# A four-layer conditioned transformer kernel: new order of all engines' work in the first two blocks

## The chip, the cores and the metric

The kernel runs on the 8 cores of one Trainium2 chip. Each core takes 2 of the 16 sequences and runs the same program; the cores don't talk to each other. The metric is the time of the slowest core in device microseconds, and the figure for the kernel before is the median of 3 runs.

A core has five engines that matter here: TensorE (PE, matmuls; its weight loads are shown as PEld), VectorE (DVE), ScalarE (ACT), GpSimd (POOL) and SyncE (SP), which only issues the loads and stores. Each engine executes its instructions in the order written and waits for semaphores that the others raise.

## The reference

Four blocks in a row on x of shape (16, 128, 128), with a condition vector per sequence. The first two are the ones that the change touches.

- Block 0: a layer norm whose gain and bias come from the condition, self attention with 16 heads of size 8, an output projection, a residual, and a second norm with the same gain and bias: `h2 + h1`.
- Block 1: graph attention. `self_feat = [v, q] @ W_self.T`; for each of 2 directions, queries of all 128 positions against keys of the first 20, with a bias and a mask from an adjacency tensor with 11 labels; `v + relu(...)`.
- Block 2: norm, one projection to queries, keys, values (16 heads of size 64) and a gated feed-forward part, rotary embedding, attention, output projections, residual.
- Block 3: RMS norm with scale and shift from the condition, for which the condition is rounded to 8 bits and a weight of 256 x 128 to three values:

```
scale = 1.0 / clip(mean(abs(w)), EPS_Q)
wq = clip(round(w * scale), -1.0, 1.0) / scale      # "ternary weights"
emb = cq @ wq + b_proj
```

These ternary weights depend only on inputs. They are needed at the very end, and they are computed in the middle of blocks 0 and 1.

## The kernel before, in words

Everything is written out by hand: `build` (the kernel's one large function) has one function per engine, in each of which small functions are defined and then called in the order in which the engine is to run them. That list of calls is the whole schedule; there is no planner. `b` is the sequence (0 or 1), and most steps stand once for each.

The names that matter, with the engine they run on:

- Block 0: `scores_by_chunk`, `last_scores` (PE) make scores; `maxima`, `shifts` (DVE) their row maxima; `maxima_t` (PE) and `maxima_s` (ACT) turn them; `scores_t` (PE) makes shifted scores, `exps` (ACT) exponentials, `values` (PE) the products with V, `values_s` (ACT) a copy, `values_t` (PE) a transpose. `attended_sums`, `attended` (DVE) divide; `attended_t` (PE), `attended_s` (ACT), `attended` (PE) project. `summed1`, `moments1`, `variance1`, `gained`, `normalised` (DVE) with `offset1`, `deviation1` (POOL) are the residual and the second norm, which ends in the tile X1. `last_scores` is the last row group of sequence 1; it waits for a maximum because of its PSUM bank.
- Block 1: `input_t` (PE), `input_s` (ACT) turn X1; `row_sums`, `rows_not_zero` (DVE); `features` (PE), `features_s` (ACT); `keys`, `queries`, `graph_values` (PE) with their copies `keys_s`, `queries_s` (ACT); `block_keys` (one half on DVE, one on POOL); `graph_scores` (PE); `affinity`, `affinity_max`, `shifted` (DVE and POOL); `graph_exps` (ACT); `graph_t`, `graph_s`, `weighted` (PE, ACT, PE); `graph_sums` to `graph_result` (DVE) end in X2.
- Block 2 begins with `moments2`, `variance2`, `centred` (DVE) and `deviation2` (POOL), `units_t` (PE) and `units` (ACT), which writes uTh and uT2.
- The condition's work: `gain_rows`, `condition_rows` (PE) and their copies to SBUF (`gain_rows_s`, `condition_rows_s`, ACT: the "row copies"), `labels` (ACT, converts the adjacency), `load_exp` (ACT, brings in the table for exponentials), `selector0` and `selector2` (ACT, expand small 0/1 tables), `condition_sums` (PE and DVE), `condition_scaled`, `condition_rounded`, `weights_scaled`, `weights_rounded` (DVE, the rounded condition and the ternary weights), `condition_t`, `final_gains`, `final_rows` (PE) with `condition_s`, `final_rows_s` (ACT) and `final_gains` (DVE).
- `high(n)` (ACT) and `low(n)` (POOL) split one sixth of block 2's weight, 128 x 512, into two parts; `low(n)` waits for `high(n)`.
- `busy(n, bank)` (PE) runs n fillers: matmuls of 128 x 512 on a constant tile, whose result nobody reads. `FILL` names their numbers.

In the kernel before, DVE computes the ternary weights (lines 933 to 944) after the first half of the norm of sequence 1 (`variance1(1)`) and before its second half (`gained(1)`, `normalised(1)`). On PE, `final_gains()` stands directly before `graph_scores(0, 0)` and waits for the last of these DVE steps:

```
            graph_values(0)
            final_gains()
            graph_scores(0, 0)
            graph_scores(0, 1)
            input_t(1)
```

DMA: SP issues all loads at the start in one list and the two stores at the end.

## Time and profile before

| | |
|---|---|
| median of 3 runs | 122.54 us (121.87 to 123.12) |
| profiled execution, its own time | 122.55 us |
| span of its slowest core (core 7) | 120.7 us |
| spans of the 8 cores | 117.9 to 120.7 us |
| PE busy | 97.9 us, 81% of the span |
| PE weight loads | 74.1 us, 61% |
| DVE busy | 71.0 us, 59% |
| ACT busy | 53.5 us, 44% |
| POOL busy | 31.0 us, 26% |

Read it so: the span is the time from the first to the last instruction of one core; the time of a run lies 1.85 us above it. No engine is busy all the time, so the chain of waits matters more than the sums. The granted clock in the profile is TensorE's: 1.00 is 2.4 GHz and 0.50 is 1.2 GHz. "L1044" is line 1044 of the kernel.

### The profile page before, as it was taken

The numbers are of one execution on the slowest core, as the hardware profiler recorded it, in microseconds if no ns is written. First come the engines' busy times: TensorE is split into PE (matmuls) and PEld (weight loads), VectorE is DVE, ScalarE is ACT, GpSimd is POOL, SyncE is SP. The second block draws the span as 40 slices with busy tenths as digits, with TensorE's granted clock in tenths as the row PEclk, the third lists the DMA queues.
The fourth block names the chain that finished last, engine by engine and source line by source line (L and its number), as shares of the span: only waits on it lengthen the run. The fifth ranks groups of instructions, "written<-read, shape, count | busy, mean of one in ns | idle before, by whom it ended". The sixth has DMA issues, their size and how long they took to land.

```text
span 120.7 us, 2008 instructions; the slowest of 8 cores (117.9 to 120.7 us)
## 1 busy us (share of the span) xinstructions
PE 97.9 (81%) x719; PEld 74.1 (61%) x719; DVE 71.0 (59%) x262; ACT 53.5 (44%) x109; POOL 31.0 (26%) x56
## 2 busy tenths in 40 slices
PE   5549988898929909899766999899994799999930
PEld 2227856553519507698624956586694699999830
DVE  0421569566469595921872674499699656355432
ACT  4123476767614500355417115766894172332110
POOL 6405300230560650630624251326400000000110
PEclk9999999999995555556999558999999999999995
DMA  4789999400000000000000000000000000000001
GB/s 76 145 293 401 301 321 365 139 0 0 5 3 3 0 0 0 0 0 0 0 0 0 5 0 0 0 0 0 11 0 0 0 0 5 0 0 0 5 0 43
DMA packets 2030, 6.40 MB, mean 53 GB/s; under 512 B 226, under 2 KB 868, under 8 KB 1764
## 3 DMA queue, kind: packets, MB, share of 16 engines
q1 hardware_dynamic: 2020, 6.27, 16.9%
q8 instruction: 6, 0.10, 0.3%
q14 instruction: 4, 0.03, 0.1%
HBM read 6.14 MB, written 0.13 MB: 52 GB/s over the span
## 4 chain that ended last, share of the span: by engine, by line
PE 56%; DVE 13%; issue 12%; DMA 6%; POOL 5%; ACT 4%; SPq 1%; POOLq 1%; DVEq 0%
DMA w_sb<-in_w 6%; PE bank L382 4%; PE bank L701 4%; PE bank L681 4%; PE bank L351 4%; PE bank L638 3%; PE bank L625 3%; PE bank L621 3%; PE bank L567 3%; PE bank L547 2%; PE bank L622 2%; PE bank L355 2%; PE bank L529 2%; PE bank L725 2%; PE bank L719 2%
## 5 line engine op out<-in xcount | busy, mean ns | idle before, releaser
L351 PE MATMUL bank<-warm 128*128 128x512 bf16 x44 | 14.1, 439 | 1.3 <-POOL warm L1672 1.3
L1712 POOL TENSOR_TENSOR w2l<-w2raw,w2h 128x512 fp32r<-128x512 f32 x6 | 7.7, 1287 | 8.1 <-ACT w2h L1460 8.1
L1567 ACT ACTIVATE P<-P 128x512 f32<-128x512 f32 x8 | 4.9, 630 | 9.8 <-DVE P L1218 9.8
L1757 POOL TENSOR_TENSOR rs<-ms,neg_half 128x1 f32<-128x1 f32 x2 | 1.2, 582 | 31.0 <-DVE ms L1244 31.0
L1747 POOL TENSOR_TENSOR qkt<-rcos,rsin 128x256 f32<-128x256 f32 x8 | 6.2, 771 | 10.3 <-DVE rsin L1173 10.3
L351 PEld LDWEIGHTS bank<-warm 128*128 128x128 bf16 x44 | 4.2, 108 | 6.7 <-issue 3.3
L382 PE MATMUL bank<-ut,w_sb 128*128 128x256 f32 x16 | 6.5, 574 | 1.8 <-DMA w_sb<-in_w 1.8
L681 PE MATMUL bank<-qkT 64*128 64x128 f32 x64 | 6.0, 304 | 2.3 <-DVE ffT L1213 1.8
L701 PE MATMUL bank<-V,P 128*128 128x65 f32 x64 | 7.6, 273 | 0.0
L701 PEld LDWEIGHTS bank<-V,P 128*128 128x128 f32 x64 | 7.5, 192 | 0.0
L1218 DVE TENSOR_TENSOR P<-bank,mask_sb 128x512 f32<-128x512 f32 x8 | 5.2, 686 | 3.8 <-PE bank L684 3.8
L900 DVE SCALAR_TENSOR_TENSOR pack<-bank,early_sb,rnd 128x256 fp32r<-128x256 f32 x8 | 3.8, 484 | 5.9 <-ACT rnd L1423 5.9
L1189 DVE CUSTOM_DVE_ANT_0 junk<-bank,mask_sb 128x128 f32<-128x128 f32 x32 | 7.2, 287 | 0.0
L1544 ACT ACTIVATE qkT<-bank 128x512 f32<-128x512 f32 x8 | 4.8, 596 | 5.0 <-PE bank L638 4.8
L1539 ACT ACTIVATE qkt<-bank 128x512 f32<-128x512 f32 x8 | 4.7, 598 | 5.0 <-PE bank L625 4.8
L681 PEld LDWEIGHTS bank<-qkT 64*128 64x128 f32 x64 | 5.1, 187 | 2.9 <-issue 2.7
L382 PEld LDWEIGHTS bank<-ut,w_sb 128*128 128x128 f32 x16 | 4.7, 306 | 3.4 <-DMA w_sb<-in_w 2.5
L621 PE MATMUL bank<-w2h,uTh 128*128 128x512 f32 x12 | 6.3, 521 | 0.4 <-ACT uTh L1533 0.4
L1423 ACT ACTIVATE rnd<-bank,part_b,early_sb 128x256 fp32r<-128x256 f32 x8 | 4.3, 563 | 4.8 <-PE bank L382 4.8
L962 DVE TENSOR_REDUCE m<-bank 128x4 f32<-128x512 f32 x8 | 5.1, 683 | 2.2 <-PE bank L392 2.2
L1166 DVE TENSOR_TENSOR rcos<-qkt,cst_sb 128x256 f32<-128x256 f32 x8 | 3.3, 418 | 4.2 <-ACT qkt L1539 4.2
L625 PE MATMUL bank<-w2h,uTl 128*128 128x512 f32 x12 | 5.4, 450 | 0.4 <-DVE uTl L1146 0.3
(225 smaller groups left out, 243.0 us busy)
## 6 DMA issues: line engine op xcount, KB each, us to landing
w2raw<-in_w SPq DMA_DIRECT2D x1, 1536.0 KB, 12.9
w_rest_sb<-in_w_rest SPq DMA_DIRECT2D x1, 1280.0 KB, 16.7
w_sb<-in_w SPq DMA_DIRECT2D x1, 576.0 KB, 6.7
w_sb<-in_w SPq DMA_DIRECT2D x1, 528.0 KB, 13.4
bc_sb<-in_bc SPq DMA_DIRECT2D x1, 454.0 KB, 7.4
adj_sb<-in_adj SPq DMA_DIRECT2D x1, 440.0 KB, 9.3
wc_sb<-in_wc SPq DMA_DIRECT2D x1, 320.0 KB, 8.1
cst_sb<-in_cst_d SPq DMA_DIRECT2D x1, 270.0 KB, 7.6
```

The lines of the kernel that those rows point to most:

```text
L351: pe.matmul(bank[into][:, :], warm[:, 0:P], warm[:, :], start=True, stop=True)
L382: pe.matmul(qk_bank(n, c)[:, 0:NB * S], w0c("qk"[n])[:, c * P:(c + 1) * P], ut[:, :, :].rearrange("p b s -> p (b s)"), start=True, stop=Tr ...
L621: pe.matmul(dst[:, :], uTh[:, b, :], w2h[:, cs], start=True, stop=False)
L625: last = pe.matmul(dst[:, :], uTl[:, b, :], w2h[:, cs], start=False, stop=True)
L681: pe.matmul(st_bank(b, 2 * p + h // 64)[:, c * S:(c + 1) * S], qkT[h:h + 64, b, 1, 4 * p + c, :], qkT[h:h + 64, b, 0, 4 * p + c, :], start ...
L701: last = pe.matmul(pv_bank(b, r)[:, c * (HD2 + 1):(c + 1) * (HD2 + 1)], P2[:, b, r, c * S:(c + 1) * S], V2[:, b, 2 * (c0 + c) + half, :], ...
L962: dve.tensor_reduce(m0[:, b, r, :], bank[S0_BANK[b][r]][:, :].rearrange("p (c k) -> p c k", c=NC0), AX, ALU.max).then_inc(a_max, 1)
L1189: dve.tensor_tensor_reduce(junk[:, n % 2, c, :], bank[RG_BANK[b][r]][:, c * S:(c + 1) * S], mask_sb[:, 0, b, :], 1.0, -3e38, ALU.add, ALU. ...
L1218: dve.tensor_tensor(P2[:, b, r, :].rearrange("p (h q) -> p h q", h=G), st_bank(b, r)[:, :].rearrange("p (h q) -> p h q", h=G), mask_sb[:, ...
L1567: act.activation(P2[:, b, r, :], P2[:, b, r, :], ACT.Exp).then_inc(c_P, 1)
L1712: pool.tensor_tensor(w2l[:, cs], w2raw[:, cs], w2h[:, cs].bitcast(F32), ALU.subtract).then_inc(s_w2l, 1)
L1747: pool.tensor_tensor(qkt[:, b, j, :].rearrange("p (h d) -> p h d", d=HD2)[:, :, 0:ROT], rcos[:, b, j % 2, :, :], rsin[:, b, j % 2, :, :], ...
```

## The change

The orders of calls on PE, DVE, ACT and POOL in blocks 0 and 1 are rewritten, one copy moves from ACT to POOL, one set of sums moves to another PSUM bank, and the numbers and places of fillers change. No arithmetic is added or removed, and SP's list of DMAs stays as it is.

- DVE: `condition_sums` goes ahead of `attended_sums(0)`. `attended_sums(1)`, `attended(1)` go ahead of `normalised(0)`. The whole norm of sequence 1 (`summed1(1)` to `rows_not_zero(1)`) goes ahead of the ternary weights, which now come after `shifted(0)` and `block_keys(1)`. `final_gains` goes behind `graph_sums(0)`.
- PE: `last_scores` goes ahead of `scores_t(0, ...)`; `condition_sums` goes ahead of `values_t(0)`; `attended_t(1)`, `attended(1)` go around `input_t(0)`; `final_gains`, `final_rows`, `condition_t` go far back; of the fillers, 6 before `maxima_t(0)`, 1 and 1 and 1 among the exponentials and 3 before `values_t(0)` go, 3 before `scores_by_chunk(1, ...)`, 2 after `values_t(1)` and three times 2 in block 1 come, and 3 before `values_t(1)` become 2.
- ACT: `labels` and `load_exp(0)` go ahead of the row copies; all `high(n)` go earlier; `selector2` goes from before `graph_exps(1, 0)` to directly before `units(0)`; `selector0` is gone, and POOL makes that tile.
- POOL: it makes `sel0`; `low(1)` and `low(2)` go ahead of `offset1(0)`.

```diff
-FILL = {"units": 1, "maxima": 6, "exps": 1, "copies": 3, "graph_exps": 8, "rotated_last": 3, "rotated": 4, "second_units": 2,
+FILL = {"units": 1, "rows": 3, "copies": 2, "graph": 2, "graph_exps": 8, "rotated_last": 3, "rotated": 4, "second_units": 2,
...
-        VT_BANK, V0_BANK, SUM_BANK = [4, 1], 6, 2
+        VT_BANK, V0_BANK = [4, 1], 6
+        SUMS = bank[0][:, 384:384 + 20]
...
                 pe.wait_ge(s_silu, 1)
-                pe.wait_ge(a_P, 6)
...
@@ PE
             condition_rows()
+            busy(FILL["rows"], 1)
             for c in range(NC0):
                 scores_by_chunk(1, range(G - 1), c, 2)
-            busy(FILL["maxima"], 0)
             maxima_t(0)
+            last_scores()
             for c in range(NC0):
                 scores_t(0, c)
-            busy(FILL["exps"], 0)
-            last_scores()
             values(0, 0)
-            busy(1, 0)
             values(0, 1)
-            busy(1, 0)
             maxima_t(1)
             values(0, 2)
             for c in range(NC0):
                 scores_t(1, c)
             values(0, 3)
-            busy(FILL["copies"], 7)
+            condition_sums()
             values_t(0)
             values(1, 0)
             attended_t(0)
             values(1, 1)
-            condition_sums()
+            attended(0)
             values(1, 2)
-            attended(0)
             values(1, 3)
             busy(FILL["copies"], 7)
             values_t(1)
-
+            busy(FILL["copies"], 3)
+            attended_t(1)
             input_t(0)
+            attended(1)
+            busy(FILL["graph"], 3)
             features(0)
-            attended_t(1)
+            busy(FILL["graph"], 3)
             keys(0)
-            attended(1)
-            condition_t()
             queries(0)
             graph_values(0)
-            final_gains()
+            input_t(1)
+            busy(FILL["graph"], 3)
             graph_scores(0, 0)
             graph_scores(0, 1)
-            input_t(1)
             features(1)
             keys(1)
             queries(1)
-            final_rows()
+            condition_t()
             graph_t(0, 0)
             graph_t(0, 1)
             graph_scores(1, 0)
             graph_values(1)
+            final_gains()
             weighted(0, 0)
             weighted(0, 1)
             graph_t(1, 0)
             graph_scores(1, 1)
+            final_rows()
             busy(FILL["graph_exps"], 2)
@@ DVE
             edge_counts()
+            condition_sums()
             attended_sums(0)
             attended(0)
             edge_values()
...
             gained(0)
+            attended_sums(1)
+            attended(1)
             normalised(0)
             row_sums(0)
             rows_not_zero(0)
-            attended_sums(1)
-            attended(1)
-            condition_sums()
-            condition_scaled()
-            edge_offsets()
-            condition_rounded()
-
-            graph_residual(0)
             summed1(1)
             moments1(1)
             variance1(1)
-            block_keys(0)
-            projected_values(0)
-            weights_scaled()
-            weights_rounded()
             gained(1)
+            edge_offsets()
+            graph_residual(0)
             normalised(1)
             row_sums(1)
             rows_not_zero(1)
+            block_keys(0)
+            projected_values(0)
+            condition_scaled()
             affinity(0, 0)
             affinity_max(0, 0)
-            final_gains()
+            condition_rounded()
             affinity(0, 1)
             affinity_max(0, 1)
+            graph_residual(1)
             shifted(0)
-            graph_residual(1)
+            weights_scaled()
             block_keys(1)
+            weights_rounded()
             affinity(1, 0)
             affinity_max(1, 0)
             projected_values(1)
             graph_sums(0)
+            final_gains()
@@ ACT
-            selector0()
+            labels()
+            load_exp(0)
             gain_rows_s()
             condition_rows_s()
-            load_exp(0)
             weights_abs()
+            high(0)
             maxima_s(0)
-            labels()
+            condition_abs()
+            high(1)
             exps(0, 0)
             exps(0, 1)
+            maxima_s(1)
             exps(0, 2)
             exps(0, 3)
-            maxima_s(1)
-            condition_abs()
+            high(2)
+            values_s(0)
             exps(1, 0)
-            values_s(0)
             exps(1, 1)
             exps(1, 2)
             attended_s(0)
             exps(1, 3)
-            high(0)
             values_s(1)
-            high(1)
+            high(3)
+            attended_s(1)
 
             input_s(0)
             features_s(0)
-            high(2)
-            attended_s(1)
             keys_s(0)
+            queries_s(0)
+            input_s(1)
+            high(4)
+            features_s(1)
             condition_s()
-            queries_s(0)
-            high(3)
-            input_s(1)
-            features_s(1)
             graph_exps(0, 0)
             keys_s(1)
             queries_s(1)
             graph_exps(0, 1)
             graph_s(0, 0)
+            graph_s(0, 1)
+            graph_exps(1, 0)
+            high(5)
             final_rows_s()
-            graph_s(0, 1)
-            high(4)
+            graph_exps(1, 1)
             selector2()
-            graph_exps(1, 0)
-            graph_exps(1, 1)
-            high(5)
 
             units(0)
@@ POOL
+            pool.tensor_copy(sel0[:, :, :], cst("sel4").unsqueeze(2).to_broadcast([P, NC0, P])).then_inc(s_selB, 1)
+
             pool.wait_ge(s_lab, 1)
...
             low(0)
+            low(1)
+            low(2)
             offset1(0)
             deviation1(0)
-            low(1)
             offset1(1)
             deviation1(1)
 
             block_keys(0)
-            low(2)
             shifted(0)
             low(3)
             block_keys(1)
```

## Rows read from the trace of the kernel before

**Rows 1.** The page: busy time of each engine, and of the cores' spans the slowest.

```profile
PE 97.9 (81%) x719; PEld 74.1 (61%) x719; DVE 71.0 (59%) x262; ACT 53.5 (44%) x109; POOL 31.0 (26%) x56
core 7: 120.7 us, clock 0.875
```

**Rows 2.** Chain of work that ended last (start us, us, what), blocks 0 and 1.

```profile
34.11 1.24 DVE X L1044
...
41.02 0.97 PE bank L536 x2
...
42.77 1.25 DVE wq L935
...
45.46 0.99 PE bank L589 x4
46.45 2.34 PE bank L547 x4
...
53.15 1.71 PE bank L355 x8
```

**Rows 3.** The same chain, from the end of block 1 on.

```profile
57.29 1.29 PE bank L567 x12
...
64.00 0.35 ACT uTh L1533
...
66.06 1.92 PE bank L567 x12
...
87.55 1.98 PE bank L629 x16
```

**Rows 4.** PE and DVE timelines (start us, us, engine line, [idle before <-releaser]).

```profile
35.40 0.33 PE L504 MATMUL bank<-early_sb,X 128*128 128x128 f32 x1 [1.79 <-DVE X L1044]
...
45.46 0.99 PE L589 MATMUL bank<-cqT,wq 128*128 128x2 f32 x4 [3.48 <-DVE wq L944]
...
24.43 0.69 DVE L962 TENSOR_REDUCE m<-bank 128x4 f32<-128x512 f32 x1 [1.75 <-PE bank L392]
...
31.98 0.29 DVE L1023 TENSOR_TENSOR h<-bank,xb 128x128 f32<-128x128 f32 x1 [1.40 <-PE bank L486]
```

**Rows 5.** DVE timeline: the same two forms of instruction, short and long.

```profile
45.61 0.35 DVE L1044 SCALAR_TENSOR_TENSOR X<-tn,rs,hb 128x128 f32<-128x128 f32 x1
...
62.23 0.35 DVE L1141 TENSOR_SCALAR xn<-X,mv,rs 128x128 f32<-128x128 f32 x1
...
71.58 0.67 DVE L1141 TENSOR_SCALAR xn<-X,mv,rs 128x128 f32<-128x128 f32 x1 [0.52 <-POOL rs L1743]
```

**Rows 6.** POOL timeline: what ran beside the long ones, and the last `low`.

```profile
33.93 1.26 POOL L1712 TENSOR_TENSOR w2l<-w2raw,w2h 128x512 fp32r<-128x512 f32 x1
...
64.08 1.27 POOL L1712 TENSOR_TENSOR w2l<-w2raw,w2h 128x512 fp32r<-128x512 f32 x1 [1.95 <-ACT w2h L1460]
...
71.45 0.72 POOL L1747 TENSOR_TENSOR qkt<-rcos,rsin 128x256 f32<-128x256 f32 x1
```

**Rows 7.** ACT timeline: `selector2` and `high(5)`.

```profile
57.28 1.07 ACT L1434 ACTIVATE sel<-cst_sb 128x1024 bf16<-128x1024 f32 x1
...
63.39 0.61 ACT L1460 ACTIVATE w2h<-w2raw 128x512 fp32r<-128x512 f32 x1
```

**Rows 8.** Stretches of core 7: length, busy us (count) PE PEld DVE ACT POOL, granted clock, DMA.

```profile
36.00:42.00 6.00, 5.84 (x22) 4.79 (x22) 4.27 (x21) 2.94 (x11) 1.68 (x4) 0.50 0.00 1
...
45.00:56.00 11.00, 10.18 (x40) 8.90 (x41) 5.56 (x15) 3.15 (x11) 2.96 (x3) 0.50 0.00 0
...
66.00:73.00 7.00, 7.00 (x27) 5.30 (x26) 4.34 (x15) 1.34 (x3) 2.38 (x4) 0.54 0.01 2
```

**Rows 9.** The same view, one microsecond: first core 2, then core 7.

```profile
36.00:37.00 1.00, 0.17 (x1) 0.14 (x1) 0.97 (x2) 0.00 (x0) 0.63 (x1) 1.00 0.02 8
...
36.00:37.00 1.00, 0.86 (x4) 0.90 (x5) 0.93 (x5) 0.04 (x1) 0.00 (x0) 0.50 0.00 0
```

**Rows 10.** The page's DMA issues (size, us to landing).

```profile
w2raw<-in_w SPq DMA_DIRECT2D x1, 1536.0 KB, 12.9
```

More of the change, by code:

```diff
@@ L491, in condition_sums @@
                 pe.wait_ge(s_silu, 1)
-                pe.wait_ge(a_P, 6)
                 for n in range(2):
-                    pe.matmul(bank[SUM_BANK][:, n * NB:(n + 1) * NB], wcc("sb")[:, n * D:(n + 1) * D],
+                    pe.matmul(SUMS[:, n * NB:(n + 1) * NB], wcc("sb")[:, n * D:(n + 1) * D],
                               siluT[:, :], start=True, stop=True)
@@ L497, in condition_sums @@
                 pe.wait_ge(s_q, 1)
-                pe.matmul(bank[SUM_BANK][:, 16:17], onesP[:, :], wq_s[:, 0:1], start=True, stop=True)\
+                pe.matmul(SUMS[:, 16:17], onesP[:, :], wq_s[:, 0:1], start=True, stop=True)\
                     .then_inc(s_sums, 1)
@@ L976, in condition_sums @@
                 dve.wait_ge(s_sums, 1)
-                dve.tensor_scalar(one_s[:, :], bank[SUM_BANK][:, 0:NB], col("cond_b")[:, 0:1], 1.0, ALU.add, ALU.add)\
+                dve.tensor_scalar(one_s[:, :], SUMS[:, 0:NB], col("cond_b")[:, 0:1], 1.0, ALU.add, ALU.add)\
                     .then_inc(s_AB2, 1)
@@ L982, in condition_sums @@
                 dve.wait_ge(s_AB2, 2)
-                dve.scalar_tensor_tensor(out=AB2T[:, 1, :], in0=bank[SUM_BANK][:, NB:2 * NB], scalar=col("cond_b")[:, 1:2],
+                dve.scalar_tensor_tensor(out=AB2T[:, 1, :], in0=SUMS[:, NB:2 * NB], scalar=col("cond_b")[:, 1:2],
                                          in1=gln2[:, :], op0=ALU.add, op1=ALU.add).then_inc(s_AB2, 1)
-                dve.tensor_scalar(wq_s[:, 1:2], bank[SUM_BANK][:, 16:17], 1.0 / (2 * D * D), EPS, ALU.mult, ALU.max)\
+                dve.tensor_scalar(wq_s[:, 1:2], SUMS[:, 16:17], 1.0 / (2 * D * D), EPS, ALU.mult, ALU.max)\
                     .then_inc(s_q, 1)
@@ L1425, in remainders @@
                         .then_inc(a_rnd, 1)
-            def selector0():
-                act.wait_ge(d_cst, 16)
-                act.activation(sel0[:, :, :], cst("sel4").unsqueeze(2).to_broadcast([P, NC0, P]), ACT.Copy).then_inc(s_selB, 1)
             def selector2():
```

## The prediction

> **What bounds the kernel now.** I read the page first [rows 1]: PE is busy for 81% of the span and no other engine for over 59%, but a share says nothing of a stage, so I went to the chain of waits. In blocks 0 and 1 the chain changes engines at nearly every step [rows 2]. Two places stand out in the timelines [rows 4]. PE is idle for 1.79 us before it may turn X1 of sequence 0, and for 3.48 us before `final_gains`, which waits for the last step of the ternary weights on DVE. Behind that wait stand both `graph_scores(0, ...)` and all of sequence 1. The ternary weights stand on DVE ahead of the second half of sequence 1's norm, so X1 of sequence 1 is made at 45.61 [rows 5]. None of this is work that the scores need: the chain runs through it because of the order alone.
>
> The second thing to see is TensorE's clock. It is 0.50 from 36 to 42 and from 45 to 56, after the idle 1.79 us, and 0.54 from 66 to 73 [rows 8]. The same 12 `weighted` matmuls take 1.29 us at the full level and 1.92 at the low one [rows 3]. Sixteen matmuls of 128 columns at the full level take 1.98, or 0.124 each [rows 3].
>
> **The change, step by step.** I laid the new order out by hand: an instruction starts when the one before it on its engine and its releaser are done, at the rows' durations, with 0.03 to 0.06 between engines. Its checkpoints are these.
>
> (1) To the end of X1(0): from 35.35 [rows 2] to about 33.85, so -1.5. `last_scores` ahead of `scores_t(0)` starts the last maximum, now at 24.43 after 1.75 us of waiting [rows 4], at about 22.7. The shifted scores of sequence 1 gain only 0.2, since `maxima_s(1)` between the exponentials now waits for `values(0, 1)`. `attended(0)` ahead of two `values`, and `condition_sums` out of their middle, let h1(0) come at 31.0 instead of 31.98 [rows 4]. The rest is the DVE instruction at 34.11: it took 1.24 us there [rows 2] and 0.35 for the other sequence [rows 5]. While it ran, POOL had a `low` from 33.93 to 35.19 [rows 6]. With `low(1)` and `low(2)` done by 28, that stall goes (-0.9). Against it, `attended_sums(1)` and `attended(1)` now stand ahead of `normalised(0)` and wait for `values_t(1)`: +0.7. On DVE, `condition_sums` (six small instructions, about 1.0) ahead of `attended_sums(0)` costs 0.4; both are in the 33.85.
>
> (2) From X1(0) to the end of both `graph_scores(0, ...)`: now 35.35 to 48.79 [rows 2], 13.4 us; then about 33.85 to 39.85, 6.0, so -7.4. The wait and the matmuls of `final_gains` go from here: 41.99 to 46.45, -4.5 [rows 2]. Features, keys, queries, graph values and scores take 7.2 us now, at the low level; at the full level, by 0.124 for each 128 columns and in proportion for longer ones, 3.9: -3.3. Three pairs of fillers at 0.21 each (512 columns at 2.4 GHz) come in, partly under waits, and `attended(1)` was in this stretch before too. X1 of sequence 1 comes at 36.9 instead of 45.96, so `input_t(1)` no longer waits.
>
> (3) From there to the end of `weighted(0, 1)`: now 48.79 to 58.58 [rows 2, 3], 9.8; then 39.85 to 47.3, 7.4, so -2.3. `final_rows` (1.71 [rows 2]) leaves, the rest runs at the full level, and two waits of about 0.6 come: ACT has `condition_s`, which waits for `condition_t`, ahead of `graph_exps(0, 0)` and `keys_s(1)`. The ternary weights, now between `shifted(0)` and `affinity(1, 0)`, end at 45.3, just before PE reaches `final_gains` at 45.5; if they came later, all of `weighted` would wait for them.
>
> (4) From there to xn of block 2: now 58.58 to 62.58 (its start at 62.23 and 0.35 [rows 5]), then 47.3 to 52.4, so +1.1. The small `final_gains` on DVE behind `graph_sums(0)` adds 0.5, less 0.3 of a short stall that goes. The rest is a new collision. POOL runs `low(5)` directly behind `deviation2(0)`. Now it waits there for `high(5)` and starts only at 64.08 [rows 6]; `high(5)` will be done long before, so `low(5)` (1.27) will start in the same moment in which `centred(0)` is released. For the price I look at a `centred` that did meet POOL: 0.67 instead of 0.35 [rows 5], ended when POOL's 71.45 to 72.17 was over [rows 6]. The bounds are 0 and 1.0; I take 0.95, as both instances [rows 2, 5] ended just after POOL. The Trainium skill says the same of the mechanism ("SBUF — State Buffer", section "Who interferes with whom"): a DVE instruction in a two-port mode, or with two SBUF inputs, and a GpSimd instruction that reads SBUF lock each other out entirely, whichever starts first. By that rule the whole `low(5)` is paid; if it did not hold for `centred`, step (4) would be about +0.15 and the time 1.0 lower.
>
> (5) From xn to uTh: now 62.58 to 64.00 [rows 3], then 52.4 to 54.3: +0.5. `high(5)` (0.61) leaves the place before `units(0)`, but `selector2` (1.07) comes there [rows 7], behind an exponential that waits for DVE.
>
> The rest is unchanged in order. Sum: -1.5 - 7.4 - 2.3 + 1.1 + 0.5 = **-9.6 us** if the clock is full from 16 to the wait at xn.
>
> At nothing I cost: `labels` and the table load ahead of the row copies (they put `scores_by_chunk(1)` 0.2 later, under DVE's maxima of sequence 0; 0.2 without that cover); `sel0` on POOL (one input of 512 columns; POOL's nearest rows are 0.72 for 256 and 1.27 for 512 with two inputs [rows 6]; needed only at 22, with all inputs there by 13); `high(0)` and `high(1)` early, under the wait for scores. `high(0)` needs w2raw, issued at 5.6 and landed 12.9 later [rows 10], at 18.5, against 20.3; a landing 1 us late would reach `maxima_s(0)`. SP's queue is as before. The bank for the sums takes a wait on exponentials away and adds none.
>
> **The clock's part.** Most fillers among the exponentials go, and in my layout PE keeps gaps: about 0.65 at 23.2 and at 25, 0.7 at 29.2, 0.6 at 42.2 and 0.7 at 43.3. The cores do not change level at the same moment: from 36 to 37 core 2, with PE nearly idle, still has 1.00 where core 7 has 0.50 [rows 9]. So the same gaps can meet one core and spare another. The metric is the slowest of eight, and I expect the full level to fail on some core in one of these stretches. The price of one such loss at 44: one `graph_scores(1, 0)`, `graph_values`, `final_gains` and `weighted` take 1.17 + 0.97 + 0.99 + 1.92 = 5.05 at the low level [rows 2, 3] and about 2.85 at the full one: 2.2 us. So -9.6 + 2.2 = -7.4. The profiled execution took 122.55 with a span of 120.7 [rows 1], 1.85 around it; it is at the median of the runs, 122.54. **122.5 - 7.4 = 115.1 us.**
>
> **The rivals.**
> - A, the clock holds on all cores up to xn: 122.5 - 9.6 = 112.9. For it: PE's gaps stay under 0.8 each. Against it: the number of cores. Chance 0.22.
> - B, the level is lost at about 30 and, as now, stays low to 56: then (2) gives only -4.5 and the extra fillers cost at 0.43 each (512 columns at 1.2 GHz), +1.3; (3) -0.5; (1) -0.5. With (4) and (5) -2.6 to -4; in the middle 119. For it: the three fillers before `values_t(0)` go, and the gap at 29.2 follows. Chance 0.15.
> - C, slower than before. Ahead of `units_t(0)` stand `final_rows` and eight fillers; at the low level they are 1.71 + 8 x 0.43 = 5.1 us. They decide once PE reaches them later than 62.6 - 5.1 = 57.5. With the low level from 26 on, `weighted` ends at 57, transposes and scores at 58.7, `units_t` can start at 63.9 instead of 62.6; with the first projections at the low level too (+1) the time is 124.5. For it: the fillers stand there as before, and `final_rows` is new. Against it: now the clock is back at 57 after dense work from 46. Chance 0.06.
> - D, the gain is not there because the wait moves: `weights_rounded` late, so that `final_gains` holds `weighted` up, and DVE is the bound at both sequences. DVE is busy 59% [rows 1], and in 36 to 42 for 4.27 of 6 us [rows 8], with work from both sequences then closer together. Worth 2 to 9 us; about 121.9 if all of it. Chance 0.07.
>
> **How the numbers follow.** The forecast has 0.50. Its own range, with 0 to 1 for `low(5)` and one or two losses of the clock, is 113.5 to 117.5. The range for 8 in 10 reaches to A below and into B above: 111.8 to 119.0. About 1% is what a measurement of this kernel can tell from no change. Faster by over 1%: 0.50 + 0.22 + 0.15 and a part of D, together 0.89; within 1%: 0.05; slower: 0.06.
>
> **What would show it.** (1) X1(0) ends at 33.9 and its instruction takes 0.35. (2) PE no longer waits before `graph_scores(0, 0)`; both end at 40 on a core with a full clock. (3) No wait at `final_gains`. (4) `centred(0)` takes over 1 us beside a `low`. (5) `selector2` stands between the exponential and uTh. The clock: at least one core of eight, likely the slowest, shows 0.50 somewhere between 30 and 51. The prediction is wrong if X1(1) is not ready by 40, if the clock is low over all of blocks 0 and 1, or if the fillers before `units_t(0)` end after xn.

## The result and the profile after

The changed kernel takes 123.08 us (median of 20 runs, 122.07 to 127.13); the kernel before takes 122.16 (median of 20, 121.03 to 124.26). The ratio is 1.0094, interval 1.0055 to 1.0133: slower by about 0.9%, where 115.1 us was forecast. The profiled execution took 123.02 us. The ratios here leave out runs in which one die stood out or whose time lay over 1.5% above the kernel's fastest; as the second kind can be the very effect studied, the median of all runs or a count of core spans stands beside a ratio that rests on few.

First the page, here that of core 5, which is as long as core 0: busy time of each engine and the granted clock in 40 slices:

```profile
PE 100.0 (82%) x717; PEld 75.7 (62%) x717; DVE 72.5 (60%) x262; ACT 52.8 (44%) x108; POOL 31.3 (26%) x57
PEclk9976999555569999555799999999985555999998
```

And of the list of cores (span, mean granted clock) the two slowest and the fastest:

```profile
core 0: 121.2 us, clock 0.828
...
core 2: 115.1 us, clock 0.882
...
core 5: 121.2 us, clock 0.828
```

The busy times are those of before to about 2 us [rows 1], so the work is the same. But core 2, with the same program, is 6.1 us shorter than core 0, and the line of clock tenths goes down to 5 three times: around 28, 54 and 97 us. The third one had no counterpart before.

The timelines of core 0 (start us, us, engine, line, instruction, idle before and its releaser), PE, DVE, ACT and POOL together:

```profile
25.07 0.65 PE L465 MATMUL bank<-P,V 128*32 128x128 f32 x8 [0.85 <-ACT P L1463]
...
41.56 1.31 PE L547 MATMUL bank<-kbd,qT 128*128 128x320 f32 x4 [0.56 <-DVE kbd L1066]
45.74 0.22 PE L574 MATMUL bank<-early_sb,cq 2*128 2x2 f32 x1 [0.80 <-DVE cq L927]
...
51.11 0.85 PE L589 MATMUL bank<-cqT,wq 128*128 128x2 f32 x4
51.82 2.79 PE L567 MATMUL bank<-VW,exT 120*128 120x54 f32 x12
...
60.19 0.27 PE L596 MATMUL bank<-early_sb,xn 128*128 128x128 f32 x1
...
88.12 0.49 PE L681 MATMUL bank<-qkT 64*128 64x128 f32 x4 [1.75 <-DVE ffT L1212]
...
36.01 0.34 DVE L1043 SCALAR_TENSOR_TENSOR X<-tn,rs,hb 128x128 f32<-128x128 f32 x1
39.32 0.34 DVE L1043 SCALAR_TENSOR_TENSOR X<-tn,rs,hb 128x128 f32<-128x128 f32 x1
...
44.45 1.24 DVE L927 TENSOR_TENSOR cq<-cq,condR 2x128 f32<-2x128 f32 x1
...
58.28 1.21 DVE L1140 TENSOR_SCALAR xn<-X,mv,rs 128x128 f32<-128x128 f32 x1
...
60.30 1.04 ACT L1427 ACTIVATE sel<-cst_sb 128x1024 bf16<-128x1024 f32 x1
61.25 0.44 ACT L1526 ACTIVATE uTh<-bank,AB2T 128x128 fp32r<-128x128 f32 x1
...
44.23 1.31 POOL L1706 TENSOR_TENSOR w2l<-w2raw,w2h 128x512 fp32r<-128x512 f32 x1
...
58.14 1.27 POOL L1706 TENSOR_TENSOR w2l<-w2raw,w2h 128x512 fp32r<-128x512 f32 x1
```

What the change was made of is there. `final_gains` (L589) has no wait in front of it any more, where 3.48 us stood [rows 4]; both X1 (L1043) take 0.34, and the second is ready at 39.66 instead of 45.96 [rows 5]. Two DVE instructions (L927 and L1140) lie beside a `low` of POOL and are long. And PE waits 1.75 us for `ffT`, the gated product in block 2, before the first second-block scores (`scores2_pair(0, 0)`).

That wait is nothing new. Core 7 of before has it in its timeline, as long:

```profile
93.68 0.49 PE L681 MATMUL bank<-qkT 64*128 64x128 f32 x4 [1.76 <-DVE ffT L1213]
```

What is new is what follows. Stretches of core 0 (length, busy us and count of PE, PEld, DVE, ACT, POOL, granted clock, DMA share, GB/s):

```profile
25.00:35.00 10.00, 9.77 (x98) 6.20 (x99) 3.69 (x15) 4.96 (x11) 2.46 (x4) 0.50 0.01 2
36.00:46.00 10.00, 8.33 (x50) 6.29 (x50) 8.82 (x25) 3.61 (x13) 4.05 (x6) 1.00 0.00 1
49.00:59.00 10.00, 10.00 (x36) 8.12 (x37) 6.30 (x20) 1.59 (x3) 3.52 (x5) 0.50 0.00 0
60.00:86.00 26.00, 24.24 (x164) 17.19 (x163) 19.13 (x109) 18.55 (x33) 7.96 (x12) 1.00 0.01 2
90.00:103.00 13.00, 12.52 (x81) 11.53 (x81) 4.74 (x10) 3.96 (x7) 0.00 (x0) 0.50 0.01 1
```

And the last of these stretches on core 2:

```profile
90.00:103.00 13.00, 12.50 (x143) 11.88 (x143) 7.14 (x16) 5.71 (x11) 0.00 (x0) 1.00 0.01 1
```

In the same 13 us both PEs are as busy, 12.5 us, but core 0 gets 81 matmuls done and core 2 143. Here the busy share hides everything and the count tells it. Seven of the eight cores drop to 0.50 at 88.0 to 89.8, 1.3 to 1.7 us behind the end of the wait, and are back at 101.7 to 103.5. Core 7 of before, in the stretch behind its wait, did this:

```profile
94.00:107.00 13.00, 12.48 (x153) 11.40 (x148) 6.64 (x16) 4.56 (x8) 0.00 (x0) 1.00 0.01 1
```

The span confirms it over all runs: of the 160 core spans of the 20 runs, 73 lie at 113 to 117 us and 87 at 119 to 125, and every run has at least one of the second kind. The metric is the slowest core, so the second kind is what is measured. These spans come with a mean clock alone; that the long ones are long by the late loss is read from the profiled run.

### The profile page after: what moved, and what is told of

Same layout as the page of the kernel before. It is cut to its first block, busy times and chain, and to the rows that moved or that the text cites. A ratio compares the mean times of both kernels' runs of the same rounds, so it can differ in the third digit from the quotient of the medians.

```text
span 121.2 us, 2003 instructions; the slowest of 8 cores (115.1 to 121.2 us)
## 1 busy us (share of the span) xinstructions
PE 100.0 (82%) x717; PEld 75.7 (62%) x717; DVE 72.5 (60%) x262; ACT 52.8 (44%) x108; POOL 31.3 (26%) x57
## 4 chain that ended last, share of the span: by engine, by line
PE 46%; DVE 20%; DMA 11%; issue 10%; SPq 4%; ACT 4%; POOL 2%; POOLq 1%; DVEq 0%
DMA w2raw<-in_w 11%; PE bank L681 6%; PE bank L701 6%; PE bank L465 3%; PE bank L719 3%; PE bank L638 3%; PE bank L567 2%; PE bank L625 2%; PE bank L621 2%; PE bank L547 2%; PE bank L725 2%; PE bank L629 2%; PE bank L453 2%; DVE xn L1140 2%; PE bank L622 2%
## 5 line engine op out<-in xcount | busy, mean ns | idle before, releaser
L681 PE MATMUL bank<-qkT 64*128 64x128 f32 x64 | 8.4, 390 | 2.1 <-DVE ffT L1212 1.8
L701 PE MATMUL bank<-V,P 128*128 128x65 f32 x64 | 9.3, 308 | 0.0
L701 PEld LDWEIGHTS bank<-V,P 128*128 128x128 f32 x64 | 9.1, 227 | 0.0
L681 PEld LDWEIGHTS bank<-qkT 64*128 64x128 f32 x64 | 7.0, 256 | 3.2 <-issue 2.7
L383 PE MATMUL bank<-ut,w_sb 128*128 128x256 f32 x16 | 5.4, 498 | 1.6 <-DMA w_sb<-in_w 1.6
L621 PE MATMUL bank<-w2h,uTh 128*128 128x512 f32 x12 | 5.4, 452 | 0.8 <-ACT uTh L1526 0.8
L465 PE MATMUL bank<-P,V 128*32 128x128 f32 x64 | 4.8, 421 | 1.5 <-ACT P L1463 1.5
L1224 DVE RECIPROCAL rc<-bank 128x4 f32<-128x4 f32 x8 | 1.5, 182 | 7.7 <-PE bank L701 7.7
L383 PEld LDWEIGHTS bank<-ut,w_sb 128*128 128x128 f32 x16 | 4.0, 260 | 2.7 <-DMA w_sb<-in_w 2.0
L1172 DVE TENSOR_TENSOR rsin<-qkt,cst_sb 128x128 f32<-128x128 f32 x16 | 5.5, 382 | 0.0
```

The lines of the kernel that those rows point to most:

```text
L383: pe.matmul(qk_bank(n, c)[:, 0:NB * S], w0c("qk"[n])[:, c * P:(c + 1) * P], ut[:, :, :].rearrange("p b s -> p (b s)"), start=True, stop=Tr ...
L465: last = pe.matmul(bank[VT_BANK[b]][c * VW0:(c + 1) * VW0, r * S:(r + 1) * S], V0[:, b, G * r + c, :], P0[:, b, r, c * S:(c + 1) * S], sta ...
L621: pe.matmul(dst[:, :], uTh[:, b, :], w2h[:, cs], start=True, stop=False)
L681: pe.matmul(st_bank(b, 2 * p + h // 64)[:, c * S:(c + 1) * S], qkT[h:h + 64, b, 1, 4 * p + c, :], qkT[h:h + 64, b, 0, 4 * p + c, :], start ...
L701: last = pe.matmul(pv_bank(b, r)[:, c * (HD2 + 1):(c + 1) * (HD2 + 1)], P2[:, b, r, c * S:(c + 1) * S], V2[:, b, 2 * (c0 + c) + half, :], ...
L1172: last = dve.tensor_tensor(rsin[:, b, j % 2, :, x1:x1 + ROT // 2], src[:, :, x0:x0 + ROT // 2], cst("sin")[:, x1:x1 + ROT // 2].unsqueeze( ...
```

## The experiments

### Is it the wait at 88 us?

**a_late** adds fillers to after, **b_late** the same to before:

```diff
             project(1, 7)
+            busy(6, 3)
             scores2_pair(0, 0)
```

> The changed kernel with six more fillers on TensorE where it waits 1.75 us for VectorE's gated product, before scores2_pair(0, 0). Theory 1: the reorder gains about 6 us in blocks 0 and 1, and a new loss of the clock after that wait (0.50 for some 13.7 us on seven of eight cores, none on core 2, which had 115.1 us) takes them back. Then all cores stay at 1.00 there, spans are 113.5 to 116, and the time is 116 to 117.5 us (ratio to before about 0.955). Theory 2: the reorder gains nothing that lasts, the low clock is only where the loss shows: the time stays at 122 to 123.5. Theory 3: the level is lost there anyway, with or without fillers, as the rest of the stretch is thin: 121 to 123, clock 0.50 after the wait.

> The kernel before with the same six fillers in the same place. Theory 1: it does not lose the clock there on any core, so the fillers change nothing: 0.995 to 1.005. Theory 2 (the fillers help by themselves, wherever the reorder stands): faster by as much as in the changed kernel. If they were too many for the wait, both would be slower by up to 0.3 us.

a_late: 118.34 us, ratio 0.9670 (0.9647 to 0.9693). b_late: 122.14, ratio 1.0007 (0.9975 to 1.0038). All 48 core spans of a_late lie at 113.5 to 116.8; the upper group is gone. So the first theory held, with a time 0.8 us above its range. Core 0 of a_late, its wait and the same stretch:

```profile
88.73 0.49 PE L681 MATMUL bank<-qkT 64*128 64x128 f32 x4 [0.46 <-DVE ffT L1212]
```

```profile
90.00:103.00 13.00, 12.48 (x144) 11.40 (x142) 7.45 (x16) 5.09 (x9) 0.00 (x0) 1.00 0.00 1
```

The fillers cut PE's wait to 0.46 us and do not delay `scores2_pair(0, 0)`: it starts 26.9 us behind uTh with them and without them (88.73 - 61.87 and 88.12 - 61.25). So what the open wait cost is the clock behind it, 1.0094 - 0.967 = 4.2% or 5.2 us (4.7 by the medians). And in the kernel before, filling the same wait is worth nothing: there the level never fell on any of the eight profiled cores.

### Is it where the wait lies? Moving it alone

**a_delay** leaves the wait open and puts 8 more fillers ahead of it in block 2, **b_delay** 10 more in before:

```diff
-            busy(FILL["rotated_last"], 0)
+            busy(FILL["rotated_last"] + 8, 0)
             turn(0, 0)
```

```diff
-            busy(FILL["second_units"], 0)
+            busy(FILL["second_units"] + 10, 0)
             turn(0, 2)
```

> The changed kernel, without the late fillers, but with 8 more fillers at the start of block 2 (before turn(0, 0)). The late wait of TensorE stays as it is, unfilled; it only comes up to 1.7 us later. Theory 1a (whether the level is lost at that wait depends on where the wait lies in time from the last change of the level): core 2, whose wait began 29.0 us after its clock came back and not 27.4, kept the clock; with the delay the other cores get there too, so most cores keep 1.00 after the wait, and the kernel with added work is faster than the changed one: 118.5 to 120.5 us. Rival 1b (the wait itself, its length and what is around it, is enough for the loss): all is as in the changed kernel, plus the fillers: 123.5 to 125.

> The kernel before with 10 more fillers ahead of turn(0, 2), so that TensorE's late wait (91.9 to 93.7 us, unfilled) comes about 1.9 us later. In the kernel before the wait began 18.6 us after the clock came back and the level held on all cores. Theory 1a (position decides): moved by some 1.9 us this wait too can lose the level, on most cores: 0.50 for over 10 us behind it, and 128 to 131 us. Rival 1b (position is nothing, the changed kernel loses the level for another reason): only the fillers are paid, 123.5 to 124.5 us, and the clock holds at the wait.

a_delay: in the profiled run no core loses the level behind the wait, which is as long as ever (core 0: 1.75 us, to 89.49), and the spans are 116.0 to 118.5. That is shorter than 121.2 with eight matmuls more. Over its 7 runs 7 of 56 core spans are above 119, against 87 of 160 without the delay. But those 7 are spread over 5 of the 7 runs, so the median is 124.06, above the kernel before; the ratio of 0.9878 (0.9815 to 0.9941) rests on the two other runs and says nothing of the metric. The long spans have become rarer per core, not rare enough for a slowest of eight.

b_delay: 127.17 us, ratio 1.0481 (1.04 to 1.0563, three of seven runs), for 2.1 us of fillers at most. Its profiled run has cores with and without the late loss. Core 0, which lost the level at 93.6, its wait in the timeline and then the stretch behind it:

```profile
92.04 0.49 PE L681 MATMUL bank<-qkT 64*128 64x128 f32 x4 [1.76 <-DVE ffT L1213]
```

```profile
94.00:107.00 13.00, 12.63 (x82) 11.63 (x82) 4.66 (x10) 3.96 (x7) 0.00 (x0) 0.50 0.01 1
```

Core 3 of the same run, which did not, in the same two views:

```profile
91.98 0.49 PE L681 MATMUL bank<-qkT 64*128 64x128 f32 x4 [1.75 <-DVE ffT L1213]
```

```profile
94.00:107.00 13.00, 12.64 (x144) 12.01 (x145) 7.02 (x16) 5.84 (x11) 0.00 (x0) 1.00 0.01 1
```

The same instruction stream and the same wait, 0.06 us apart counted from each core's start, and the spans are 125.0 and 119.0. From uTh to the end of the span it is 64.1 us on core 0 and 58.1 on core 3. (Of this run cores 0 to 5 are read; cores 6 and 7 were granted 0.81 where the others had 1.00.) So a loss of this kind can be made in the old kernel too, by moving its harmless wait. Neither the length of the wait nor its distance from the last return of the level tells the two cases apart: here it began 20.4 to 21.2 us after the return on the three cores that lost the level and 20.1 to 20.4 on the three (3, 4 and 5) that kept it; in before 18.6 to 20.3 (all kept), in after 27.3 to 27.6 (seven lost) and 29.0 (core 2, kept). What is shown is that moving the wait, with more matmuls ahead of it, changes how many cores lose the level, once down and once up, and that cores of one run differ; by which rule stays open.

### What else does the clock take? Blocks 0 and 1

**a_block0** puts into after the eight fillers in block 0 that answer to some of those taken out. **a_late_hold** has these, the six late ones, and seven more in block 1:

First the eight:

```diff
+            busy(2, 0)
             values(0, 0)
+            busy(1, 0)
             values(0, 1)
             maxima_t(1)
+            busy(3, 3)
             values(0, 2)
...
             values(1, 0)
+            busy(2, 7)
             attended_t(0)
```

The seven of a_late_hold in block 1:

```diff
+            busy(3, 1)
             condition_t()
             graph_t(0, 0)
+            busy(2, 1)
             graph_t(0, 1)
+            busy(2, 1)
             graph_scores(1, 0)
```

> The changed kernel with 8 fillers in block 0 alone: 2 before values(0, 0), 1 before values(0, 1), 3 behind maxima_t(1), 2 before attended_t(0). The changed kernel has 12 fewer than before in these places, and lost the clock between 21.5 and 25 us on all cores, where the kernel before held it to 34 to 38. Theory: the missing fillers are the cause. Then most cores hold 1.00 past 30, or have it back at 28, and xn comes 3 us or more earlier than in the changed kernel. Rival: the level falls there anyway, since the copies of maxima stand between the exponentials; then xn comes at 58 as before. The time is open, since the late wait moves with it: 116 to 118 if it holds, 120 to 123 if not.

> The changed kernel with the six late fillers and 15 more in the gaps of blocks 0 and 1: 2 before values(0, 0), 1 before values(0, 1), 3 behind maxima_t(1), 2 before attended_t(0), 3 before condition_t, 2 before graph_t(0, 1), 2 before graph_scores(1, 0). Theory 1: with the gaps filled the clock holds from 15 us on, the losses at 24 and at 48 us go, and the blocks run as in the hand layout of the prediction: xn at 52 to 53, spans 109 to 112, time 111 to 113.5. Rival: the fillers fill waits that are sometimes shorter than they are and cost their own 15 x 0.21 = 3.2 us, while the clock holds only in part: 114 to 118, no better than with the late ones alone.

In the profiled run of a_block0 five of eight cores keep the full level from 15 us at the latest to over 42; the other three lose it at 23.3 to 27.4, for 3.4 us instead of ten to fourteen. X1(0) ends at 31.2 to 34.6 on the five, against 34.9 to 36.5 on the cores of after. That fillers in these gaps hold the level up is shown. They do not all stand where the old ones stood, so that the missing old ones let it fall is likely and not shown one by one. The time says less: 115.7 to 121.74 over 7 runs with a median of 120.67; 21 of 56 core spans lie at 116.6 to 119.9, against 110.0 to 115.8 for the rest. The late wait is still open, and its loss would make such a second group, but in the profiled run no core lost the level there, so this isn't shown. No ratio could be given.

a_late_hold: 117.08 us, ratio 0.9537 (0.9495 to 0.958), 1.3% below a_late. That is less than the early level should give, and 3.6 us above what was expected. On core 6 it is full from 16 to 57 us, and then this comes in the timeline:

```profile
54.25 1.20 DVE L1147 TENSOR_SCALAR xn<-X,mv,rs 128x128 f32<-128x128 f32 x1
...
55.51 0.33 PE L596 MATMUL bank<-early_sb,xn 128*128 128x128 f32 x1 [1.18 <-DVE xn L1147]
```

The stretch behind it:

```profile
57.00:67.00 10.00, 9.21 (x30) 7.19 (x31) 4.63 (x16) 3.23 (x8) 2.38 (x4) 0.50 0.01 2
```

PE, now early, waits 1.18 us for the blocked `centred`, and all eight cores lose the level there for 7 to 10 us. A stall of 0.86 us on DVE was passed on as up to 3.5 us of low clock: from uTh to the end of the span it is 57.4 us (56.3 to 57.4 on the eight cores), against 53.9 on core 1 of a_hold_lock below, where no core loses the level here. In the profiled run of a_block0 both kinds stand side by side: its three cores on which PE waits 1.18 us at this place lose the level and need 56.5 to 56.6 us from uTh on, its five cores without that wait keep it and need 53.9.

### What does the collision at `centred` cost?

**a_late_lock** holds `low(5)` back until xn is there, and moves `selector2` ahead of the exponentials of sequence 1:

```diff
             graph_s(0, 1)
+            selector2()
             graph_exps(1, 0)
             graph_exps(1, 1)
-            selector2()
...
             deviation2(0)
+            pool.wait_ge(c_xn, 1)
             low(5)
```

> The changed kernel with the six late fillers, low(5) waiting for centred(0), and selector2 ahead of graph_exps(1, 0) again. Theory 1 (the steps 4 and 5 of the prediction hold): centred(0) takes 0.35 instead of 1.21 us, and uTh comes up to 1.5 us earlier, so the time is 1.0 to 1.5 us below the run with the late fillers alone. Rival: units_t(0) then waits for the eight fillers before it, which ended at 59.5 in the changed kernel, after xn: 0 to 0.4 us of gain from the first and about 1.0 from the second at most.

117.09 us, ratio 0.9565 (0.9541 to 0.9588), 1.1% below a_late, or 1.25 us. Core 0:

```profile
58.22 0.35 DVE L1140 TENSOR_SCALAR xn<-X,mv,rs 128x128 f32<-128x128 f32 x1
59.38 0.44 ACT L1526 ACTIVATE uTh<-bank,AB2T 128x128 fp32r<-128x128 f32 x1
```

With POOL held off, the same instruction takes 0.35 instead of 1.21 on all cores, and uTh starts 1.16 us behind the start of xn instead of 2.97 in after (2.96 in a_late). That is what steps (4) and (5) of the prediction said, measured together, as the run has both changes. Not every core gets all of it: on the slowest, core 7, uTh starts 2.24 behind the start of xn, because PE reaches `units_t(0)` only at 61.25, 1.5 us after the end of xn, behind the eight fillers. That is the rival of the expectation, on part of the cores.

### All of it together, and without the late fillers

**a_hold_lock** is a_late_hold with the edits of a_late_lock. **a_hold_lock_nolate** is the same without `busy(6, 3)`.

> All together: the changed kernel with the late fillers, the 15 fillers in blocks 0 and 1, low(5) waiting for centred(0), and selector2 ahead of graph_exps(1, 0). Theory: the two gains add, as they lie in different stretches: 117.1 with the fillers less 1.2 to 1.7 from steps 4 and 5, so 115.4 to 115.9. Rival: with the clock held, units_t(0) waits for the eight fillers before it, and half of the second gain is lost: 116.3 to 117.

> The fastest kernel so far (changed kernel, 15 fillers in blocks 0 and 1, low(5) behind centred(0), selector2 early) without the six late fillers. In it the clock held from 15 us on on most cores. Theory 1a: the level can now be lost at the unfilled late wait on some cores and not on others, as the wait is no longer tied to an earlier change of the level; spans fall into two groups 5 to 7 us apart, and the slowest core makes the time 116 to 119. Rival: the late fillers are only needed where the level was lost before: 0.915 as with them.

a_hold_lock: 113.2 us (111.2 to 118.73), ratio 0.9154 (0.9078 to 0.923) on three of its six runs, the fastest kernel of the study. It is 2.2 us below the range that was expected from adding the two gains. They do more than add: without the wait at `centred` none of the eight cores loses the level there, as all do in a_late_hold. On core 1 (span 107.8) the level is full from 13.8 to 106.0, here two stretches of it:

```profile
16.00:30.00 14.00, 12.32 (x177) 7.69 (x174) 11.34 (x28) 10.52 (x23) 5.68 (x4) 1.00 0.60 211
30.00:45.00 15.00, 12.85 (x88) 8.57 (x88) 12.57 (x36) 7.01 (x23) 6.23 (x10) 1.00 0.01 2
```

Its timeline, `centred` and the late wait:

```profile
52.72 0.35 DVE L1147 TENSOR_SCALAR xn<-X,mv,rs 128x128 f32<-128x128 f32 x1
...
80.76 0.49 PE L681 MATMUL bank<-qkT 64*128 64x128 f32 x4 [0.46 <-DVE ffT L1219]
```

a_hold_lock_nolate: ratio 0.955 (0.946 to 0.9641), on three of its six runs; median 119.93. In its profiled run five cores lose the level at 80.9 to 81.7 and have spans of 112.7 to 113.4; the other three keep it and have 108.8 to 111.1. The five are those whose level had not fallen once before, the three had lost it at 22.8 to 23.3 and got it back. Core 0:

```profile
82.00:95.00 13.00, 12.73 (x82) 11.17 (x80) 5.07 (x10) 3.95 (x7) 0.00 (x0) 0.50 0.01 1
```

Again 82 matmuls in 13 us. Six fillers (1.3 us of matmuls, by the 0.21 each of the prediction, inside a wait) are worth 4% by the ratios here as they were in a_late, and nothing in the kernel before.

### How much is the ternary move?

**b_tern** makes that part of the change alone in before: `weights_scaled`, `weights_rounded`, `final_gains` (PE and DVE), `final_rows` and `final_rows_s` go where they stand in after. **b_tern_late** is the same with `busy(6, 3)` in the late wait. **a_tern_back** is a_late with this part, `condition_scaled`, `condition_rounded`, `condition_t` and `condition_s` put back; its four DVE steps stand together behind `variance1(1)`, where in before the first two came ahead of `summed1(1)`. The PE part of b_tern:

```diff
             graph_values(0)
-            final_gains()
             graph_scores(0, 0)
...
             graph_values(1)
+            final_gains()
             weighted(0, 0)
```

> The kernel before with one part of the change alone: the ternary weights on VectorE behind shifted(0) and block_keys(1), and final_gains and final_rows (TensorE, VectorE, ScalarE) behind graph_values(1) and graph_scores(1, 1). Nothing else is moved, all fillers are those of before. Theory 1: this part carries the gain of blocks 0 and 1 (the wait of 3.48 us and 0.99 of matmuls before graph_scores(0, 0) go): xn comes 4 to 6 us earlier than in the kernel before. Whether the time follows depends on the late wait: 116.5 to 118.5 if the clock holds there, 121 to 123 if not. Rival: the gain needs the other moves too (the norm of sequence 1 after attended(1), ScalarE's order), and xn comes less than 2 us earlier.

> The same with the six late fillers before scores2_pair(0, 0). Theory 1: 116.5 to 118.5 us on all cores, level with the changed kernel with late fillers (118.3), since its fillers of block 0 also keep the clock from 24 to 34 us, which the changed kernel loses on every core. Rival: less than 1% below the kernel before.

> The changed kernel with the late fillers, but with the ternary weights, the rounded condition, condition_t, final_gains and final_rows in the places of the kernel before (ahead of gained(1), and final_gains ahead of input_t(1) and graph_scores(0, 0)). Theory: this one part carries the gain. Without it the rest of the change is worth nothing or costs: 0.995 to 1.02 of the kernel before. Rival: the norm of sequence 1 ahead of features(0), ScalarE's order and the early low parts gain by themselves: 0.975 to 0.985.

b_tern: ratio 0.9535 (0.9474 to 0.9597) on three of seven runs, spans in the profiled run 110.8 to 114.0; over all runs the median is 119.25. Of its 56 core spans 50 lie at 110.3 to 115.1 and 6 at 117.5 to 121.3, and these 6 make the median. b_tern_late: 0.9553 (0.9453 to 0.9652) on two of six runs, median 117.75. a_tern_back: 0.9855 (0.9781 to 0.9928) on three of six runs, 119.48 to 120.06 us. So the move of the ternary weights, put alone into the old order with its old fillers, gives about what the whole change and the late fillers give together (by the ratios a little more, by the medians of all runs 0.9 us less). With it taken out the rest of the change, late fillers included, is worth 1.5%: more than the nothing that was expected, little beside the move. Core 2 of b_tern:

```profile
32.40 1.23 DVE L1044 SCALAR_TENSOR_TENSOR X<-tn,rs,hb 128x128 f32<-128x128 f32 x1 [0.82 <-POOL rs L1718]
41.73 0.35 DVE L1044 SCALAR_TENSOR_TENSOR X<-tn,rs,hb 128x128 f32<-128x128 f32 x1
...
55.01 0.35 DVE L1141 TENSOR_SCALAR xn<-X,mv,rs 128x128 f32<-128x128 f32 x1
```

It reaches xn at 55.36, 4.1 us ahead of after's core 0, although its X1 of sequence 0 still meets a `low` and its X1 of sequence 1 comes 2.4 us later: its cores keep the level to 36 or 48 us, and `centred` meets no POOL.

## Why the prediction was wrong

The checkpoints beside each other (start or end in us, counted from the start of the core's span; a_hold_lock's core 1 is the changed order with fillers and a full clock):

| | before, core 7 | forecast, full clock | after, core 0 | a_hold_lock, core 1 |
|---|---|---|---|---|
| end of X1(0) | 35.35 | 33.85 | 36.35 | 33.11 |
| end of `graph_scores(0, ...)` | 48.79 | 39.85 | 42.87 | 39.63 |
| end of `weighted(0, ...)` | 58.58 | 47.3 | 54.61 | 48.85 |
| end of xn | 62.58 | 52.4 | 59.49 | 53.07 |
| start of uTh | 64.00 | 54.3 | 61.25 | 53.88 |
| from there to the end of the span | 56.7 | 56.7 | 60.0 | 53.9 |

**The steps that failed** are two: "The rest is unchanged in order", a term put at nothing, and the clock's part, put at one loss. They share the 8.0 us between 115.1 and 123.08: 3.3 from uTh on, 4.7 ahead of it.

"The rest is unchanged in order" let everything from uTh on pass at 56.7 us. In order it is unchanged, in time it is not, twice over. It lost 13.7 us of full clock behind the wait at 88 on seven cores; on core 2, which kept it, the last line of the table is 115.1 - 61.27 = 53.8. And it is 53.8 and not 56.7 because the low stretch of before at 66 to 73 [rows 8] is gone in after: the kernel before lost the level at 62.9 to 66.5 on its eight cores, and after does not. Core 7 of b_late shows the price of that stretch inside one kernel: there too the level does not fall behind uTh, and the last line is 54.4, against 56.7 to 57.1 on its seven neighbours. The prediction quoted that stretch and did not ask whether it would stay. So the last line is -2.9 + 6.2 = +3.3 against the 0 put down, and on the path to uTh after is 2.75 ahead of before. Sum +0.5, as the spans have it (121.2 and 120.7). The clock's part held one loss, 2.2 us, and -9.6 + 2.2 = -7.4 ahead of uTh; measured are -2.75 there, with two losses of ten to fourteen us each on every core, and collisions as told in steps (2) and (3). Without the late loss the time is a_late's 118.34: still above the forecast's own range (113.5 to 117.5), inside the wide one (111.8 to 119.0), which the measured 123.08 is not.

**Step (1)**, X1(0): the place and the 0.34 us are right, and the forecast of 33.85 stands between core 1 of a_hold_lock (33.11) and after (36.35). The 2.5 us that after is later than forecast go with the clock: the five cores of a_block0 that kept it have X1(0) at 31.2 to 34.6. It went at 21.5 to 25.0 on all eight cores, back at 33.4 to 36.8. The prediction had the gaps right (0.65 at 23.2 and at 25; they are 0.62 and 0.85), and priced one loss at 44. Before, the level lasted to 34 to 38 with fillers near those gaps, and a_block0 shows that fillers in them hold it.

**Step (2)**, no `final_gains` ahead of the scores: right. From X1(0) to the end of both scores 6.5 us, with 6.0 forecast; the difference is a wait of 0.56 for `block_keys`, behind an instruction on DVE that took 1.00 beside POOL (0.29 for the other sequence).

**Step (3)**: 11.7 us instead of 7.4 in after, 9.2 on the core with a full clock. The 2.5 us between them is what the second loss of the level, at 47 to 49, costs at least, where 2.2 was put down. One term of that price was read too low: the 12 `weighted` priced at the low level by the 1.92 us from 66.06 [rows 3] ran their first 0.4 us at the full one, as core 7 of before falls at 66.5; in the timelines, which count the overlap with the neighbours too, twelve of them take 2.79 wholly at the low level (after) and 1.52 at the full one (a_hold_lock). The 1.8 us that are over even at the full clock have two parts: seven fillers of a_hold_lock (1.5 us at most, as far as they lie in no wait), which after doesn't have, and DVE/POOL collisions that were not foreseen. How the 1.8 us divide between the two is not measured. The last two steps of `condition_rounded`, on two partitions, took 0.73 and 1.24 beside POOL's `shifted(0)` and `low(3)`, where the same form takes 0.28 in b_tern, and the scaling of the ternary weights 0.95 beside `block_keys(1)`, where it takes 0.34 in b_tern. PE's 0.80 us ahead of `condition_t` in after are the doing of the first two. The same search as for `low(5)`, made for every `low`, would have found them.

**Step (4)**, the collision: right in mechanism and near in size, 1.21 where 1.30 was put down (0.35 + 0.95), and ended 0.08 us after `low(5)`. By the rule of the Trainium skill ("SBUF — State Buffer", section "Who interferes with whom") the two lock each other out, and the traces agree: 1.21 beside POOL, 0.35 with POOL held off. From `weighted` to xn it is 4.9 us, 5.1 forecast.

**Step (5)**: right in kind, `selector2` stands in front of uTh; 61.25 is 1.76 behind the end of xn, 1.9 forecast. PE's late start of `units_t(0)` has no part in it: it is at 60.19 on core 0 and at 59.57 on core 2, right behind xn, and uTh starts 2.97 behind the start of xn on both.

**The rivals.** C gave the right sign for the wrong place. Its mechanism is there, the eight fillers hold `units_t(0)` up to 60.19 after the end of xn at 59.49, but for 0.7 us, and `selector2` hides them. The prediction had named this as one of its signs of being wrong, and on core 0 it came. B (level lost early and low to 56) came in part: lost early, but back for 10 to 14 us in between. A held on no core. D did not come: the ternary weights end at 49.99, a microsecond before PE asks for them. No rival had a loss of clock behind block 1, and that is where the sign was made. The trace of before held the hint for it, a 1.75 us wait of PE on all eight cores that ends at 90.9 to 93.7, with nothing to see behind it; the prediction does not name it.

## What to carry to other kernels

When the order of early work is changed, go through every wait of TensorE over a microsecond that comes later, harmless ones too, and ask what happens if it moves by a few microseconds; filling it ahead of time cost nothing here (b_late, ratio 1.0007) and saved 4%. For a stage of which nothing changes, compare matmuls done per microsecond, not busy shares, and compare the last stage on all cores: with the slowest of eight as the metric, something that hits each core half of the time hits every run. A GpSimd instruction that becomes free to run earlier should be laid beside each DVE instruction in its new time, not only the one where it ends.

## What the runs showed of the hardware

- A low level once entered lasts: behind a wait of 1.75 us TensorE ran at 0.50 for 13.7 us although PE was busy 12.5 of 13 us, and 81 matmuls took the place of 143.
- The same kernel with the same wait, 0.06 us apart on two cores of one run, lost the level on one and kept it on the other (b_delay, 125.0 and 119.0 us).
- More work can shorten a core: eight more matmuls ahead of the wait took the upper group of core spans from 87 of 160 to 7 of 56, and left the metric no better.
- An instruction of DVE on only 2 partitions is held up by POOL like a large one: 1.24 us against 0.28.
- A wait of 1.18 us before `units_t(0)` was enough for all eight cores to fall to 0.50 in a_late_hold; with 0.33 in the same place none of the eight of a_hold_lock did. In the kernel before, with 0.61 there and more short waits behind it, all eight fell too, 2 to 4 us later.

Not settled: which property of a wait, beside its length, decides whether the level falls; what made the long spans of the runs without a profile; and how the lead that most cores of b_tern have over those of a_late divides between block 0's old fillers and the free `centred`.
